# The last output tile of a gated attention and feed-forward block, scaled and added by another engine

### What is the reference?

```python
x = x + tanh(g_xattn) * xattn(layernorm(x), ctx, ...)        # cross-attention, 16 heads
x = x + tanh(g_ffn) * ffn(layernorm(x), Wm, Wp, Wc1, Wc2)    # output: (2, 1024, 256) float32
# ffn: up to 3 steps; step 1 uses the first 1024 hidden units:
#   h = relu(x Wm^T); x_new = h Wp^T
#   a top-k over a score of the pooled x_new gives a new mask; if novelty < 0.7, stop
```

### Which lines change?

For tile 15, ScalarE's scaling and GpSimd's adding in two halves are taken out. VectorE calls `add_ffn(15)` after the operation that writes the flag and before it reads the flag. The store of tile 15 waits for VectorE's tenth `y_ready` in place of GpSimd's eighth `y_added`.

```diff
-        def cuts(t):
-            return [slice(0, P), slice(P, D)] if t == TILES - 1 else [slice(0, D)]
@@ SyncE
-            for k0, k1, n, done in ((0, CT - 1, 6, y_out[c]), (CT - 1, CT, 8, y_last)):
-                sp.wait_ge(y_added, n)
-                sp.dma_start(ot[c][:, k0:k1, :], yo[:, c % 2, k0:k1, :]).then_inc(done, 16)
+            sp.wait_ge(y_added, 6)
+            sp.dma_start(ot[c][:, 0:CT - 1, :], yo[:, c % 2, 0:CT - 1, :]).then_inc(y_out[c], 16)
+            sp.wait_ge(y_ready, 10)
+            sp.dma_start(ot[c][:, CT - 1:CT, :], yo[:, c % 2, CT - 1:CT, :]).then_inc(y_last, 16)
@@ GpSimd
-            for t in range(9, TILES):
-                for n, cut in enumerate(cuts(t)):
-                    pool.wait_ge(y_scaled, t - 8 + n)
-                    pool.tensor_tensor(yo[:, t // CT % 2, t % CT, cut], yo[:, t // CT % 2, t % CT, cut],
-                                       resid[:, t, cut], ALU.add).then_inc(y_added, 1)
+            for t in range(9, TILES - 1):
+                pool.wait_ge(y_scaled, t - 8)
+                pool.tensor_tensor(yo[:, t // CT % 2, t % CT, :], yo[:, t // CT % 2, t % CT, :],
+                                   resid[:, t, :], ALU.add).then_inc(y_added, 1)
@@ ScalarE
-            for t in range(9, TILES):
+            for t in range(9, TILES - 1):
...
-                for cut in cuts(t):
-                    act.activation(yo[:, t // CT % 2, t % CT, cut], ps[:, y_bank(t), cut], ACT.Copy,
-                                   scale=tg[:, 1:2]).then_inc(y_scaled, 1)
+                act.activation(yo[:, t // CT % 2, t % CT, :], ps[:, y_bank(t), 0:D], ACT.Copy,
+                               scale=tg[:, 1:2]).then_inc(y_scaled, 1)
@@ VectorE
             dve.tensor_scalar(flag[:, :], ps[0:1, BC[1], 0:1], need[0:1], NEW_MAX, ALU.add, ALU.is_gt).then_inc(flag_ready, 1)
+            dve.wait_ge(y_out[1], 16)
+            add_ffn(TILES - 1)
             dve.wait_ge(flag_ready, 1)
```

### What did one profiled run look like?

One profiled execution on the slowest core, in us unless ns is written; L12 is line 12 of the kernel. 1 busy time (PEld: TensorE's weight loads), 2 busy tenths in 40 slices (PEclk: granted clock), 3 DMA queues, 4 the chain that ended last, 5 costly groups with the idle time before them and its releaser, 6 DMA issues.

```text
span 331.9 us, 5047 instructions
## 1 busy us (share of the span) xinstructions
PE 321.3 (97%) x1886; PEld 284.8 (86%) x1886; DVE 224.2 (68%) x511; ACT 164.5 (50%) x339; POOL 121.2 (37%) x122
## 2 busy tenths in 40 slices
PE   7889999999899999999999999999999999999995
PEld 6278898789789888989888889998889998889994
DVE  4389986456676878887778865568576675543680
ACT  3489864475354465464665544235455425542411
POOL 4353011006314632966244752350531522830121
PEclk9999999999999999999999999999999999999998
DMA  3993000070000000000000000000000019100011
GB/s 108 395 342 111 1 2 0 0 253 1 0 2 0 1 2 0 3 1 0 2 0 3 0 0 2 0 2 0 0 3 1 2 47 235 35 0 2 0 65 67
DMA packets 10275, 14.02 MB, mean 42 GB/s; under 512 B 1259, under 2 KB 8841, under 8 KB 10121
## 3 DMA queue, kind: packets, MB, share of 16 engines
q1 hardware_dynamic: 9889, 13.66, 12.7%
q10 hardware_dynamic: 296, 0.01, 0.0%
q0 software_dynamic: 64, 0.01, 0.0%
HBM read 11.58 MB, written 2.10 MB: 41 GB/s over the span
## 4 chain that ended last, share of the span: by engine, by line
PE 83%; DVE 10%; DMA 2%; ACT 2%; SPq 1%; issue 1%; POOL 0%; POOLq 0%; DVEq 0%; ACTq 0%
PE ps L1453 18%; PE ps L1455 17%; PE ps L1454 17%; PE ps L1616 10%; PE ps L1618 5%; PE ps L1638 5%; PE ps L1587 3%; DMA Wkv_s<-in_L_xattn_Wkv_dram 2%; PE ps L1569 2%; PE ps L1524 2%; DVE small L1090 1%; PE ps L1653 1%; DVE small L1113 1%; DVE kn L1226 1%; DVE Wql L1274 1%; PE ps L1473 1%
## 5 line engine op out<-in xcount | busy, mean ns | idle before, releaser
L567 POOL TENSOR_TENSOR E<-E,small 128x1248 f32<-128x1248 f32 x16 | 36.4, 2275 | 83.8 <-DVE small L1150 83.8
L1616 PE MATMUL ps<-VW,ph 128*128 128x512 f32 x160 | 58.7, 403 | 0.0
L830 ACT ACTIVATE ph<-ps 128x512 fp32r<-128x512 f32 (+1 forms) x48 | 23.5, 526 | 60.8 <-PE ps L1638 60.8
L1618 PE MATMUL ps<-VW,pl 128*128 128x256 f32 x160 | 44.9, 281 | 0.0
L1192 DVE TENSOR_TENSOR pl<-ps,ph 128x512 fp32r<-128x512 f32 (+1 forms) x48 | 27.4, 599 | 20.6 <-ACT ph L830 20.6
L1616 PEld LDWEIGHTS ps<-VW,ph 128*128 128x128 f32 x160 | 30.1, 188 | 6.9 <-issue 0.2
L1453 PE MATMUL ps<-Ah,xnh 128*128 128x390 f32 (+1 forms) x96 | 33.9, 353 | 0.0
L1454 PE MATMUL ps<-Al,xnh 128*128 128x390 f32 (+1 forms) x96 | 33.8, 352 | 0.0
L1455 PE MATMUL ps<-Ah,xnl 128*128 128x390 f32 (+1 forms) x96 | 33.8, 352 | 0.0
L1141 DVE TENSOR_TENSOR E<-ps,small 128x390 f32<-128x390 f32 (+1 forms) x48 | 27.2, 587 | 7.2 <-PE ps L1455 6.4
L561 POOL TENSOR_TENSOR xnl<-xf,xnh 128x512 fp32r<-128x512 f32 x8 | 11.2, 1394 | 54.8 <-ACT xnh L766 54.8
(11 more groups left out here) (204 smaller groups left out, 793.9 us busy)
## 6 DMA issues: line engine op xcount, KB each, us to landing
resid<-in_x_dram SPq DMA_DIRECT2D x4, 512.0 KB, 7.4
w_c<-in_L_ffn_Wc_dram SPq DMA_DIRECT2D x2, 768.0 KB, 7.6
out_dram<-yo SPq DMA_DIRECT2D x3, 512.0 KB, 7.9
Wkv_s<-in_L_xattn_Wkv_dram SPq DMA_DIRECT2D x2, 512.0 KB, 6.7
wq_raw<-in_L_xattn_Wq_dram SPq DMA_DIRECT2D x1, 1024.0 KB, 9.7
Wkv_s<-in_L_xattn_Wkv_dram SPq DMA_DIRECT2D x1, 1024.0 KB, 11.6
wqT<-in_L_xattn_WqT_dram SPq DMA_DIRECT2D x1, 1024.0 KB, 14.2
Wo_s<-in_L_xattn_Wo_dram SPq DMA_DIRECT2D x1, 1024.0 KB, 16.2
```

The costliest lines, as they stand in the source:

```text
L567: pool.tensor_tensor(E[:, t % 2, 0:PACK].rearrange("p (h j) -> p h j", h=HEADS), E[:, t % 2, 0:PACK].rearrange("p (h j) -> p h j", h=HEADS ...
L830: act.activation(ph[:, k0:k1, :], ps[:, BT[n % 2], 0:P * (k1 - k0)].rearrange("p (m t) -> p m t", t=P), ACT.Copy).then_inc(p_hi, 1)
L1616: pe.matmul(ps[:, BV, :], ph[:, m, :], VW[b][:, m, :, :].rearrange("p a c -> p (a c)"), start=m == 0, stop=False)
L1618: mm = pe.matmul(ps[:, BV, 0:D], pl[:, m, :], VWh[b][:, m, :], start=False, stop=m == KT - 1)
```

### How long did it take before?

| what | value |
|---|---|
| median of three runs | 333.03 us (333.02 to 333.07) |
| profiled execution, own time | 333.65 us |
| its span in the trace | 331.9 us |
| granted TensorE clock, mean | 0.997 of full speed |
| PE busy | 321.3 us, 97% |
| DVE busy | 224.2 us, 68% |
| ACT busy | 164.5 us, 50% |
| POOL busy | 121.2 us, 37% |

### Faster or slower?

The kernel needs nearly the same time, 0.16% more.

The changed kernel takes 333.76 us (median of 22 runs, 333.59 to 333.91), the kernel before 333.12 us over its 22 runs (333.02 to 333.81). The ratio is 1.0016 with a 95% interval of 1.0009 to 1.0022: slower by 0.16%, about 0.5 us (the medians lie 0.64 us apart), where 0.8 us less had been forecast. The profiled execution of before, at 333.65 us, lay 0.5 us above its median, so the two spans, both 331.9 us, hide this difference.

The account below looks back on a forecast made before the run. The prediction took the serial tail behind the last projection as the bound: tile ready at 327.90 + 0.48 = 328.38, store issued 0.82 us earlier, so 333.03 - 0.82 = 332.21 us; 8 times in 10 between 331.9 and 332.75.

Parts of the forecast that it names:

- three-step tail: After tile 15's last matmul: ScalarE scales from 327.90, GpSimd adds to 329.20, store issued 329.23; one VectorE operation saves 0.82 us.
- VectorE is free: Before tile 15's operation: VectorE's flag operation ends at 326.67 us, 1.2 us before TensorE is done, so its queue is no obstacle.
- VectorE's later branch costs nothing: At the flag branch: VectorE reaches it at about 328.4 instead of 326.67 us; GpSimd's 329.20 still fitted, so nothing expected.
- an engine's exit close behind the store: At the kernel's end: an exit the trace doesn't show might leave only part of the gain, perhaps 332.6 us.
- the store lands 2.2 us after its issue: Last 128 KB store: lands 2.2 us after issue, and the chunk's first store, landing by 328.32, doesn't collide with it.
- The slower way that was named: Three changed instruction streams: code fetched at other points, one stall over 1 us, about 333.5 us; slower by over 0.2%: 0.04.

### Why was the prediction wrong?

The forecast was 0.8 us less (332.2 us); the kernel became 0.5 to 0.6 us slower (333.76 against 333.12 us, ratio 1.0016). The main cause of the slowdown: the operation on tile 15 was put ahead of VectorE's branch on the flag, so the branch came at 328.5 instead of 327.7 us, and VectorE, which needs about 3 us from that branch to the end of its program, became the last engine, draining at 331.6 instead of 330.6 us. With VectorE's code for the untaken general path left out of the changed kernel, VectorE drained at 328.9 us and the slowdown was gone (333.37 against 333.46 us of the kernel before on that chip). With TensorE's left out instead, the store was waited for until only 330.7 us, VectorE drained at 331.9 us, and the kernel still took 334.04 us against 333.45 us.

- That the three-step tail on ScalarE and GpSimd would shrink to one VectorE operation of 0.48 us, and the last store be issued 0.82 us earlier, was right: 0.84 us (328.39 instead of 329.23 us).
- That VectorE is free and TensorE's end doesn't move was right: the operation started at 327.88 us.
- That VectorE's later branch costs nothing, because GpSimd branched at 329.20 us and still finished in time, was the step that failed. One engine's way out was priced by another's, and the exits were said not to stand in the trace, though their drains do. GpSimd and ScalarE drain some 0.2 us after their branch; VectorE took 2.9 us before and 3.1 us after. Its branch jumps over the long general path: with that path replaced by one nop it drained 0.2 us after the branch (328.65 to 328.89 us in the changed kernel), and with the operation put behind the branch, the operation waited 2.9 us for nothing but its own issue (335.49 us in all). The prediction named an engine's exit close behind the store as what could eat part of the gain, about 332.6 us; it stood only 1.0 us ahead of the end in the trace and an estimated 0.5 us in a median execution, and after a move of 1.0 us it was the end. The branches were misplaced too: VectorE's stood at 327.7 us before the change and not at 326.67, behind a read of the flag that took 0.99 us, and GpSimd's at 329.1 and not at 329.20 us. So VectorE's branch moved by 0.8 us and not by 1.7.
- That the store lands 2.2 us after its issue whenever it is issued was the second wrong term: 2.9 us in the changed kernel. The 2.2 us were no fixed price either: in the kernel before without VectorE's general path the store landed after 1.7 us. The earlier store meets a 16 KB packet of instructions that belongs to TensorE's general path. With VectorE's code alone left out, the slowdown was gone but no gain came (333.37 against 333.46 us, the store landing after 2.7 us). With TensorE's left out as well, the store landed after 1.7 us and the time was 332.37 against 333.45 us, 0.26% less. So a saving of the forecast size was there, behind two bounds that the forecast didn't reckon with; the kernel before with both codes left out was not run, so that its own share in the 0.26% is open.
- The slower way that was named, code fetched at other points, was the right kind of mechanism. The forecast of 333.5 us for it lies near the 333.76 us measured, but it was told as an unlikely accident of layout, whereas no new stall came in: the one that VectorE already had before the change only began 0.8 us later, in line with the place of the branch, and every run was slower than the old median (333.59 to 333.91 us). That the two times lie close is luck.

Before the change, the trace already held the warning: on the line that closes the block VectorE drained at 330.6 us, 2.9 us after its branch at 327.7 us. The Trainium skill, page "Runtime: NRT & Kernel Launch", section "Instruction fetch mechanics", says that a taken branch whose target is outside the two pages of code that an engine holds stalls until the target's page has been fetched by DMA. VectorE's runs agree: about 3 us with the code between, 0.2 us without it, and 8 KB of instructions fetched by DMA in those 3 us (328.8 to 329.1 us in the kernel before, 329.8 to 330.1 us in the changed one). How much code VectorE holds, no run here shows.

Not settled: the views don't show on which DMA engine a packet ran, so that TensorE's instruction packet and the store's late packets shared one is inferred from their going together. The sixteen completion signals of the store fit it: in the changed kernel fifteen came by 330.4 us and the last at 331.3 us, and with both codes left out all came between 329.9 and 330.1 us. Why TensorE, which jumps over a general path too, drains 0.4 us after its branch, and why 16 KB are then fetched for it all the same, wasn't tried.

### What carries over to other kernels?

Before moving work onto an engine near the end, look at when every engine drains, not only at the chain that ends last: an engine that looks idle may still have a branch and a jump ahead of it. Work put ahead of a branch over much code can delay the jump; here VectorE's drain moved back by 1.0 us, past all its slack, for a saving of 0.8 us. Slack is better read from a median execution than from one that ran 0.5 us long. And a store moved earlier at the very end can run into code that is fetched for other engines as they leave.

### What did the hardware show that was not expected?

- VectorE's branch past its long general path cost 2.9 to 3.1 us up to the next instruction, in every kernel that had that code; without it the drain followed after 0.2 us. TensorE's branch past its own showed no such stall: 0.4 us to its drain.
- A 128 KB store at the end landed 1.7 us after its issue with no instruction fetch in its way, and 2.7 to 2.9 us after it when it was issued 0.4 us before one of 16 KB. In the kernel before, in the same kernel with VectorE's branch held back, and in the changed kernel without TensorE's general path it took 2.0 to 2.2 us. The 16 KB packet took 1.4 us on one engine in the changed kernel, from its share in the stretch from 328.7 to 329.7 us:

```profile
q8 instruction: 1, 0.02, 8.5%
```

That is 8.5% of 16 engines' 1 us, so 1.36 us.
